# Six node classes for four in a graph kernel: rounds and history gather only edges whose destination is itself a source

### What is the reference?

```
def step(f, _):
    up = jnp.maximum(f[edge_dst] - f[edge_src], 0.0) * sqrt_w
    inf_norm = jax.ops.segment_max(up, edge_src, num_segments=n)
    inf_norm = jnp.maximum(inf_norm, 0.0)
    return (f + inf_norm, None)
out, _ = jax.lax.scan(step, signal, None, length=itr)     # itr = 10
...
x = _layernorm(x + _L0_gnn_ref(x, edge_weight, src, dst, 10), axis=-1)
...
msg = feat_src[src] + edgeFeat
agg = jax.ops.segment_sum(msg, dst, num_segments=N)
rst = agg @ weight
x = _layernorm(x + _L1_gnn_ref(x, edge_attr_32, L1_gnn_weight, L1_gnn_bias, src, dst), axis=-1)
```

### What does the change do?

The classes A are divided. AR1 and AU1 hold nodes with exactly one active edge and at most three edges; AR2 and AU2 hold the other nodes of A, and also all nodes of B with four edges or more. The layer of an edge is now ordered so that active edges come first. In AR1 and AU1, therefore, only layer 0 changes, and rounds and history fetch only that layer; AR2 and AU2 fetch all layers as before. The history has six blocks. Each read class has its own semaphores for stores and rounds; AR2's 19 columns are gathered first in a round and iterated first. `finish` is divided into a `begin` and an `end`; for the unread classes each block has its own, and block b's `end` stands behind the iterations of block b+1. Layers of one column are subtracted and scaled together.

```diff
-AR, BR, AU, BU = range(4)
-CAPS = [[58, 20, 5, 1, 1, 1, 1], [70, 11, 2, 1, 1, 1, 1], [89, 31, 7, 1, 1, 1, 1], [106, 17, 2, 1, 1, 1, 1]]
+AR1, AR2, BR, AU1, AU2, BU = range(6)
+CAPS = [[52, 14, 3], [6, 6, 3, 1, 1, 1, 1], [70, 11, 2], [80, 22, 4], [10, 10, 4, 1, 1, 1, 1], [105, 17, 2]]
...
-BLOCK_COLS = 21
+BLOCK_COLS = 20
...
             def publish(k, iteration):
-                n = CAPS[k][0]
+                n = CAPS[k][0] + (CAPS[AR2][0] if k == AR1 else 0)
                 sp.wait_ge(s_ahead, ahead)
...
             def round_of(it):
-                for c in range(COL0[AR], COL0[AR] + COLS_OF[AR]):
-                    nc.gpsimd.indirect_dma_start(rec[:, c, 0:C], None, tab_d[it], read_index(c),
-                                                 bounds_check=P * HC - 1, oob_is_err=False).then_inc(s_round, 16)
+                for k, n in ((AR2, COLS_OF[AR2]), (AR1, CAPS[AR1][0])):
+                    for c in range(COL0[k], COL0[k] + n):
+                        nc.gpsimd.indirect_dma_start(rec[:, c, 0:C], None, tab_d[it], read_index(c),
+                                                     bounds_check=P * HC - 1, oob_is_err=False).then_inc(s_round[k], 16)
...
-                pool.wait_ge(s_tab, (1 + HIST + it) * 16)
+                for k in (AR1, BR):
+                    pool.wait_ge(s_tab[k], (1 + it) * 16)
                 round_of(it)
...
-            for n, k in puts.items():
+            for n, ks in enumerate(((BR,), (BU,), (AR1, AR2))):
                 pool.wait_ge(s_made, n + 1)
-                new_rows(k)
+                for k in ks:
+                    new_rows(k)
                 history(n + 2)
             for b in range(5, len(UN_BLOCKS)):
                 history(b)
-            pool.wait_ge(s_made, 4)
-            new_rows(AU)
+            for b, (k, lo, hi) in enumerate(UN_BLOCKS):
+                pool.wait_ge(s_made, 4 + b)
+                new_rows(k, lo, hi)
...
-            for b in range(2, len(UN_BLOCKS)):
-                fill_history(b)
-            root_new(4, AU)
+            for b, (k, lo, hi) in enumerate(UN_BLOCKS):
+                if b + 2 < len(UN_BLOCKS):
+                    fill_history(b + 2)
+                root_new(4 + b, UNREAD_AT[k] + lo, UNREAD_AT[k] + hi)
...
             v.wait_ge(s_rec4d, 16)
+            v.wait_ge(s_degp, 16)
+            v.wait_ge(s_order, 16)
...
             for it in range(1, ITERATIONS):
-                v.wait_ge(s_round, it * COLS_OF[AR] * 16)
-                if it < ITERATIONS:
-                    v.wait_ge(s_tab, (HIST + it) * 16)
-                    v.wait_ge(s_hist, (HIST + it) * 16)
-                iterate_class(AR)
+                v.wait_ge(s_tab[AR1], it * 16)
+                v.wait_ge(s_hist[AR1], it * 16)
+                v.wait_ge(s_round[AR2], it * COLS_OF[AR2] * 16)
+                iterate_class(AR2)
+                v.wait_ge(s_round[AR1], it * CAPS[AR1][0] * 16)
+                iterate_class(AR1)
                 if it < HIST:
                     v.sem_inc(s_ahead, 1)
                 background(it)
...
                 v.sem_inc(s_hwant[h], 1)
-            finish(AU)
+                if before:
+                    before.end()
+                before = Finish(k, lo=lo, hi=hi)
+                before.begin()
+            before.end()
```

More of the change, by code:

```diff
@@ L23 @@
 FAR = 1 << 20
-AR, BR, AU, BU = range(4)
-CAPS = [[58, 20, 5, 1, 1, 1, 1], [70, 11, 2, 1, 1, 1, 1], [89, 31, 7, 1, 1, 1, 1], [106, 17, 2, 1, 1, 1, 1]]
-COL0 = [sum(sum(c) for c in CAPS[:k]) for k in range(4)]
+AR1, AR2, BR, AU1, AU2, BU = range(6)
+CLASSES = 6
+SMALL = 3
+CAPS = [[52, 14, 3], [6, 6, 3, 1, 1, 1, 1], [70, 11, 2], [80, 22, 4], [10, 10, 4, 1, 1, 1, 1], [105, 17, 2]]
+COL0 = [sum(sum(c) for c in CAPS[:k]) for k in range(CLASSES)]
+GROUPS = [k * DEGS + d for k in range(CLASSES) for d in (range(1, DEGS) if k in (AR2, AU2) else range(SMALL))]
+LAYERS = [k * DEGS + d for k in range(CLASSES) for d in range(len(CAPS[k]))]
+NGR = CLASSES * DEGS
+READ_AT = {AR1: 0, AR2: CAPS[AR1][0], BR: CAPS[AR1][0] + CAPS[AR2][0]}
+UNREAD_AT = {AU1: 0, AU2: CAPS[AU1][0], BU: 0}
 COLS_OF = [sum(c) for c in CAPS]
@@ L78, in unread_blocks @@
 def unread_blocks():
[L80 to L86, removed]
+    blocks = []
+    for k in (AU1, AU2):
+        caps, lo = CAPS[k], 0
+        gathered = caps[:1] if k == AU1 else caps
+        while lo < caps[0]:
+            hi = lo
+            while hi < caps[0] and sum(max(0, min(c, hi + 1) - lo) for c in gathered) <= BLOCK_COLS:
+                hi += 1
+            blocks.append((k, lo, hi))
+            lo = hi
     return blocks
@@ L480, in block_layers, with gathered_layers @@
             return found
-        PUT_ORDER = [BR, BU, AR, AU]
-        PUT_COLS = {k: CAPS[k][0] for k in range(4)}
+        def gathered_layers(b):
+            return block_layers(b)[:1] if UN_BLOCKS[b][0] == AU1 else block_layers(b)
         def lresd_of(h, n):
@@ L1794, in iterate_class @@
                 iterate(k, 0, layers_of(k, 0, CAPS[k][0]), ends_of)
-            stored = Count(s_tab, 32)
-            begin(AR)
-            iterate_class(AR)
+            for k in (AR1, AR2):
+                begin(k)
+                iterate_class(k)
             v.sem_inc(s_ahead, 1)
@@ L1842, in _ @@
                 background(it)
-            finish(AR)
-            begin(AU)
-            for b, (lo, hi) in enumerate(UN_BLOCKS):
+            finish(AR1, AR2)
+            begin(AU1)
+            begin(AU2)
+            before = None
+            for b, (k, lo, hi) in enumerate(UN_BLOCKS):
                 h = b % 2
-                layers = block_layers(b)
-                landed = sum(sum(n for _, n, _ in block_layers(q)) for q in range(h, b + 1, 2))
+                layers, gathered = block_layers(b), len(gathered_layers(b))
+                landed = sum(sum(n for _, n, _ in gathered_layers(q)) for q in range(h, b + 1, 2))
                 v.wait_ge(s_hgot[h], landed * 16)
```

289 lines of the change are left out of this document (169 added, 120 removed).

### What did one profiled run look like?

How to read it: one execution, slowest core, us unless ns; L and a number is a source line. 1 busy time by engine, 2 the same in 40 slices (tenths; PEclk the granted TensorE clock), 3 DMA queues, 4 the chain that set the end, 5 groups by cost and what they waited for, 6 DMA issues and landing times.

```text
span 4137.6 us, 16171 instructions
## 1 busy us (share of the span) xinstructions
PE 351.0 (8%) x2106; PEld 316.3 (8%) x2106; DVE 2233.4 (54%) x4217; ACT 112.1 (3%) x203; POOL 3035.1 (73%) x2859
## 2 busy tenths in 40 slices
PE   1100000001000000000000000000000000254445
PEld 1000000000000000000000000000000000244444
DVE  9878889798111441644555873107312440376768
ACT  0000000000000000000000000010000000010101
POOL 7777777777677757777777777777777637777770
PEclk9999999999999999999999999999999999677666
DMA  1222112294122561332332011011101201345453
GB/s 34 24 41 31 21 26 30 44 27 31 30 44 26 126 114 16 108 87 76 107 92 61 9 31 28 11 30 34 36 26 38 74 13 38 94 125 132 126 127 105
DMA packets 451224, 235.29 MB, mean 57 GB/s; under 512 B 335515, under 2 KB 408590, under 8 KB 449962
## 3 DMA queue, kind: packets, MB, share of 16 engines
q1 hardware_dynamic: 267344, 95.48, 11.6%
q0 software_dynamic: 93200, 74.29, 10.8%
q10 hardware_dynamic: 90570, 64.49, 6.6%
HBM read 132.91 MB, written 110.93 MB: 59 GB/s over the span
## 4 chain that ended last, share of the span: by engine, by line
POOL 38%; issue 15%; DVE 12%; DMA 4%; PE 2%; SPq 1%; POOLq 1%; DVEq 0%; ACT 0%
POOL arena L836 19%; POOL x_d L849 8%; POOL arena L827 6%; POOL arena L844 3%; DMA hist_d<-arena 2%; DVE arena L1908 2%; DVE arena L1905 2%; POOL arena L895 2%; PE ps_all L1098 2%; DVE ps_all L1699 1%; DVE ps_all L1702 1%; DVE arena L1706 1%; DMA arena<-m_d 1%; SPq L714 1%; DVE arena L1922 1%
## 5 line engine op out<-in xcount | busy, mean ns | idle before, releaser
L836 POOL DMA_INDIRECT arena<-tab_d,arena x783 | 827.4, 1057 | 267.6 <-issue 238.2
L768 POOL DMA_INDIRECT arena<-in_x_dram,arena x784 | 820.5, 1047 | 261.3 <-issue 255.0
L1699 DVE TENSOR_TENSOR ps_all<-arena 128x288 f32<-128x288 f32 (+8 forms) x110 | 126.5, 1150 | 973.0 <-DMA arena<-tab_d,arena 571.6
L827 POOL DMA_INDIRECT arena<-rec_d,e_idx x434 | 481.4, 1109 | 151.3 <-issue 134.4
L895 POOL DMA_INDIRECT arena<-x_d,arena x392 | 437.7, 1117 | 123.5 <-issue 123.5
L849 POOL DMA_INDIRECT x_d<-arena x323 | 324.2, 1004 | 153.1 <-issue 98.1
L1098 PE MATMUL ps_all<-arena 128*128 128x128 f32 x1176 | 233.8, 387 | 274.4 <-DVEq L1912 274.4
L1098 PEld LDWEIGHTS ps_all<-arena 128*128 128x128 f32 x1176 | 224.1, 296 | 284.4 <-issue 251.8
L1075 PE MATMUL ps_all<-ident,arena 128*128 128x128 f32 x98 | 17.6, 333 | 2524.3 <-DVEq L1880 2524.3
L1075 PEld LDWEIGHTS ps_all<-ident,arena 128*128 128x128 f32 x98 | 13.5, 170 | 2527.7 <-issue 2462.7
L844 POOL DMA_INDIRECT arena<-hist_d,arena x131 | 140.7, 1074 | 43.8 <-issue 39.6
(11 more groups left out here) (237 smaller groups left out, 1444.5 us busy)
## 6 DMA issues: line engine op xcount, KB each, us to landing
x_d<-arena ACTq DMA_DIRECT2D x48, 520.0 KB, 2.9
arena<-x_d SPq DMA_DIRECT2D x48, 520.0 KB, 4.2
arena<-in_x_dram,arena POOLq DMA_INDIRECT x784
rec_d<-arena ACTq DMA_DIRECT2D x14, 896.0 KB, 10.3
arena<-tab_d,arena POOLq DMA_INDIRECT x783
arena<-in_x_dram ACTq DMA_DIRECT2D x48, 256.0 KB, 2.8
out_dram<-arena ACTq DMA_DIRECT2D x48, 256.0 KB, 2.4
tab_d<-arena SPq DMA_DIRECT2D x9, 1120.0 KB, 4.4
```

The lines of the kernel that those rows point to most:

```text
L768: nc.gpsimd.indirect_dma_start(hidden[h][:, c, a * C:(a + 1) * C], None, x, bass.IndirectOffsetOnAxis(ap=gx[:, a, g * GC + c:g * GC + c + ...
L827: nc.gpsimd.indirect_dma_start(rec[:, c, :], None, rec_d, bass.IndirectOffsetOnAxis(ap=e_idx[:, c:c + 1], axis=0), bounds_check=ROWS - 1, ...
L836: nc.gpsimd.indirect_dma_start(rec[:, c, 0:C], None, tab_d[it], read_index(c), bounds_check=P * HC - 1, oob_is_err=False).then_inc(s_round ...
L1699: done.inc(V.tensor_tensor(rise(n, at), ends_of(col, n, at), own[:, 0:n, :], ALU.subtract))
```

### What were the times without the change?

| | us |
|---|---|
| median of 3 runs | 4143.27 (4142.44 to 4147.1) |
| the profiled execution | 4139.38 |
| its span | 4137.6 |
| POOL busy | 3035.1 (73%) |
| DVE busy | 2233.4 (54%) |
| PE busy | 351.0 (8%) |

### What did the forecast say?

The prediction took POOL's end-to-end indirect DMAs, about 1.3 us each, plus its waits to bound the kernel from first record to last new row. Its terms summed to -306.6 us, giving 3834 us, range 3800 to 3888 us.

### Did it help?

Faster: a run takes 7.4% less time than it did.

| | before | after |
|---|---|---|
| median, us | 4145.19 (4 runs, 4142.44 to 4147.76) | 3840.43 (4 runs, 3836.04 to 3841.71) |
| profiled execution, us | 4139.38 | 3841.35 |
| its span, us | 4137.6 | 3839.4 |

The changed kernel takes 0.9265 of the time, 95% interval 0.925 to 0.9279. The forecast was 3834 us with a range from 3800 to 3888. The span became 298.2 us shorter where the sum said 306.6.

What follows compares the result with a forecast made beforehand.

Steps and rivals of the forecast that it cites:

- Part 1: Nine rounds: 71 gathers each for 87, so 144 fewer at 1.297 us, 186.8 us gained.
- Part 2: Other POOL counts: records ahead of rounds gain 10.4 us, records between rounds lose 3.9 us, history gains 29.7 us.
- Part 3: Before round 0: separate store counters remove POOL's wait for all nine BR stores, 29.4 us gained.
- Part 4: DVE in the rounds: its iterations stay covered, costing nothing; if misjudged, 5 to 10 us in one round.
- Rival (a): The rounds become DVE's, as loads of x blocks take twice as long: 54 us more, 3888 us; chance 0.07.
- Part 5: The end: block-by-block readiness removes POOL's 55.0 us wait, with 30 us to spare, and a 4.2 us wait for ScalarE.
- Part 6: New rows: DVE work that now runs beside POOL costs 5 us, bounds 0 and 10.
- The literal reading: New rows: a shared-port rule taken literally lets all 55 us of DVE work block POOL, the gain 50 us less.
- Part 7: Index stage: changed DVE work is hidden by a later wait, up to 43 us of it, and costs nothing.
- Rival (b): DVE stretches round gathers everywhere to 1.443 us each: 43 us more, 3877 us; chance 0.05.
- (c): Gathers are paid by rows moved, so the rounds keep their time: 187 us more, 4021 us; chance 0.03.
- (d): A class overflows its columns and the kernel takes its general path, 26.6 ms of indirect DMAs; chance 0.02.

Runs made afterwards that it cites:

- e2: The changed kernel, but POOL waits for all nine of BR's stores again before round 0: 3858.84 us, ratio 0.9323.
- e3: The changed kernel, but POOL stores no AU1 or AU2 new row before the last block is finished, as before: 3894.71 us, ratio 0.9412.
- e10: The changed kernel with BU's rows held in PSUM during its iterations, so its large operations have at most one SBUF input: 3804.42 us, ratio 0.9198.
- e1: The changed kernel, but each round also gathers AR1's other 17 columns, whose rows the bounds check skips: 4034.07 us, ratio 0.9744.
- e7: The kernel before, with only separate store counters for AR and BR added: 4116.65 us, ratio 0.9944.
- e9: The changed kernel, but DVE waits for the whole round before it iterates AR2, then AR1: 3835.75 us, ratio 0.9262.
- e5: The changed kernel with the scaling left out of BU's iterations from the second on: 3840.69 us, ratio 0.9273.

### Why was the prediction right, step by step?

**Part 1, the rounds: right in kind, 9 us too much in this run.** The nine rounds took 885.2 us for 1063.1, 177.9 us less, where 186.8 were forecast. This is the term that was mis-sized. "That cost belongs to the DVE work, so it stays when gathers go" was the right idea, but I took the cost to be unchanged, and it grew by 8.9 us: 7.2 in the sixth round alone (119.2 before, 105.7 now, from its first gather's start to its last one's end; at 1.297 us a gather 6.4 and 13.6 over), against 2.2 less in the seventh. These two repeat in the runs with the same rounds (105.6 and 102.5 to 102.6 us in e2 and e3). The first five rounds don't: 487.3 us here, 482.6 in e2, 479.2 in e3. So some 5 us of the 8.9 are the change's and the rest this run's; e3's nine rounds, 876.6 us, would have met the forecast, with its five quicker rounds hiding the slower sixth. The sixth holds the ten iterations of BU's first block. Before, one iteration, from subtraction to subtraction:

```profile
2293.54 1.68 DVE L1699 TENSOR_TENSOR ps_all<-arena 128x1408 f32<-128x1408 f32 x1
2293.56 1.00 POOL L836 DMA_INDIRECT arena<-tab_d,arena  x1 [0.30 <-issue]
2294.86 1.22 POOL L836 DMA_INDIRECT arena<-tab_d,arena  x1 [0.31 <-issue]
...
2302.88 1.69 DVE L1699 TENSOR_TENSOR ps_all<-arena 128x1408 f32<-128x1408 f32 x1
```

and after:

```profile
2145.46 1.63 DVE L1744 TENSOR_TENSOR ps_all<-arena 128x1408 f32<-128x1408 f32 x1
2146.38 1.58 POOL L849 DMA_INDIRECT arena<-tab_d,arena  x1 [0.30 <-issue]
...
2149.43 0.85 DVE L1747 SCALAR_TENSOR_TENSOR arena<-arena 128x544 f32<-128x544 f32 x2
2149.57 1.45 POOL L849 DMA_INDIRECT arena<-tab_d,arena  x1 [0.31 <-issue]
...
2153.00 1.63 DVE L1744 TENSOR_TENSOR ps_all<-arena 128x1408 f32<-128x1408 f32 x1
```

The two engines run in step. Before, 9.34 us held seven gathers, and only one of them was held, by 0.22 us: in nine of the ten iterations a gather began 0.02 to 0.03 us after the long subtraction and was not held. I read that as a lucky phase. Now the iteration is 7.54 us, since BU has three layers instead of seven, and of its five gathers two are held, by 0.58 and 0.45 us: ten times 1.03 us for ten times 0.22, 8.1 us, against the 7.2 seen. I had counted nothing for BU's shorter iteration. That the holding is what costs is shown: in e10 the sixth round takes 94.9 us and the seventh 92.0. That it grew by BU's shorter iteration and not by the missing gathers is borne out by e1: with 88 gathers a round its iterations are 7.54 us again, and its sixth round, 126.1 us, is 12.0 over. No run changes the rhythm alone.

**Part 2: right.** Records ahead 403.9 us for 415.6 (11.7 gained, 10.4 forecast); between the rounds 200.7 for 198.8 (1.9 lost, 3.9 forecast). History 149.8 us for 179.1 without its wait (29.3 gained, 29.7 forecast).

**Part 3: right in the sum, wrong in its working.** POOL waits for nothing before round 0, as forecast. But the counters alone are worth some 24 us (e2, e7) where I put 29.4. BR's shorter and earlier chain, which I left out as I did BU's, would have taken part of the wait without them.

**Part 4: right, with more cover than I gave it.** DVE's idle time before an iteration was 52.2 us, then 19.3 (forecast 19.6); the smallest, at the end of the fifth round, 7.5 (forecast 3.4). At the end of the sixth I forecast 5.5 us too little, and there were 18.7 us over:

```profile
2220.98 1.90 DVE L1744 TENSOR_TENSOR ps_all<-arena 128x1664 f32<-128x1664 f32 x1 [18.68 <-DMA arena<-tab_d,arena]
```

The same omission, now in my favour: ten iterations of BU, 1.8 us shorter each, are 18 us, and the round itself lost 13.5 us instead of 21.8. AR1's iteration took 8.1 us (forecast 8.3), AR2's 4.0 (4.5). POOL never waited more than 0.3 us for read rows, and e9 shows that 4 us more are covered as well, but for 1.3 us once. Rival (a) falls with it: the loads of x blocks cost DVE 103.7 us in 21 waits, where it was 102.0.

**Part 5: right.** DVE's last finish of the first layer, and the first of the last 90 new rows:

```profile
3056.51 1.04 POOL L862 DMA_INDIRECT x_d<-arena  x1 [0.30 <-issue]
...
3116.97 0.18 DVE L1826 RECIPROCAL arena<-arena 128x4 f32<-128x4 f32 x1
```

DVE ends 61 us after POOL's last history gather, where I estimated 72; POOL needs the first AU2 row at 3160.3 us, so the spare is 43 us instead of 30. e3 puts the price of the old order at 51 to 61 us.

**Part 6: 6 us where I took 5, by a cause I doubted.** From the end of the last round to the last new row it is 578.6 us for 661.5, 82.9 less, where parts 2, 5 and 6 give 83.9. Inside it the 70 new rows took 99.0 us for 90.3, 8.7 us, and the new rows behind them gave part of it back. Of the 70, 17 took over 1.05 us, where before it was 2. The row that I set against the Trainium skill's rule, 90.3 us for 70, had 180 DVE instructions in 48.9 us, 0.27 us each and 0.47 at the longest, beside the new rows now up to 0.87: short ones hold little. The literal reading, 50 us, was far too much as well, for a gather is held only by what is left of the operation in which it begins. By the 0.86 us above an estimate follows: a gather of 1.00 us is lengthened only if it begins more than 0.14 us before that operation's end.

**Part 7: right.** First record at 1099.0 us, before 1100.2, the wait of 15.7 us as it was.

The balance: 8.9 us from the rounds, 2.8 from the last layer (666.5 us for 663.7; its code is unchanged, and it ranges from 663.7 to 667.8 us over these runs), 1.0 from the stretch of part 6, less 1.3, 2.0 and 1.1 gained in the records and before them: 8.3 of the 8.4 us between forecast and span. It is the balance of one run: the rounds and the last layer each move by 4 to 8 us between runs of the same code, so of its terms only those of the sixth and seventh round are firm to 1 us. Rival (b) asked for 1.443 us a gather everywhere; as much came in two of nine rounds. (c) falls by e1, (d) by the result.

### What carries over to other kernels?

Where an engine issues small indirect DMAs end to end, count instructions: each has its price even when it moves nothing, and a removed one gives that price back only if no wait stands behind it, so look for the work that covers the next store. A stall between two engines that read the same memory shows in single rows of the timeline, not in busy shares; where a long DVE operation with both inputs in SBUF runs beside a stream of POOL's indirect DMAs, put one input into PSUM (here 25.3 us of 261.1). When a class of data is reshaped, cost every loop that runs over it, also those that the diff doesn't show: here seven layers became three in two classes, which moved a wait, a reserve and a rhythm.

### What did the runs show of the hardware?

An indirect DMA on POOL begun during a DVE subtraction with both inputs in SBUF ended 0.86 us (0.85 in e5) behind that operation's end, for short and long ones alike: 1.58 us beside one of 1.63 us, 2.48 beside one of 2.20. In the changed kernel 73 indirect DMAs began in such a subtraction of 0.8 us or more: 61 took over 1.1 us and ended 0.85 to 0.87 us behind it, and all but two of the others began within 0.15 us of its end. Of the 161 that began in a scaling or an addition of that length with one input in PSUM, none took over 1.01 us.

Not every overlap holds the DMA. Before the change, nine gathers that began 0.02 to 0.03 us after a subtraction took their usual 1.00 us, and the subtractions 1.68 to 1.69 instead of 1.63 us. And PSUM as the second input costs DVE nothing: 2.19 us for 1952 elements, 2.20 with both in SBUF. One of the longest holds in BU's iterations:

```profile
2254.62 2.20 DVE L1746 TENSOR_TENSOR ps_all<-arena 128x1952 f32<-128x1952 f32 x1
2254.75 2.92 POOL L849 DMA_INDIRECT arena<-tab_d,arena  x1 [0.30 <-issue]
```

(e5's timeline: 2.92 us where 1.00 is usual.)
